# TensorE's fillers of the last stage: 256-column matmuls in place of transposes, and three more after the first tile

**Trace summary.** How to read it: one execution, slowest core, us unless ns; L and a number is a source line. 1 busy time by engine, 2 the same in 40 slices (tenths; PEclk the granted TensorE clock), 3 DMA queues, 4 the chain that set the end, 5 groups by cost and what they waited for, 6 DMA issues and landing times.

```text
span 251.3 us, 5830 instructions; the slowest of 8 cores (246.6 to 251.3 us)
## 1 busy us (share of the span) xinstructions
PE 222.1 (88%) x2131; PEld 175.8 (70%) x2131; DVE 185.0 (74%) x620; ACT 157.9 (63%) x431; POOL 104.0 (41%) x148
## 2 busy tenths in 40 slices
PE   0584999899999999999999996399998989999695
PEld 0334688688888888888887874387666877859663
DVE  4268838887888989999898874459935999626912
ACT  3135449888888899888889852097848303543210
POOL 0050508989598648978653003100051440420400
PEclk9996899999999999999999999799999999999955
DMA  6999362024220272212000002100000000000000
GB/s 126 276 264 298 114 148 77 10 68 141 91 86 1 83 209 69 65 63 62 7 1 3 4 0 66 71 4 0 3 0 0 0 3 1 0 3 0 3 0 21
DMA packets 7875, 15.33 MB, mean 61 GB/s; under 512 B 1440, under 2 KB 4768, under 8 KB 7840
## 3 DMA queue, kind: packets, MB, share of 16 engines
q1 hardware_dynamic: 7840, 14.89, 20.7%
HBM read 14.75 MB, written 0.13 MB: 59 GB/s over the span
## 4 chain that ended last, share of the span: by engine, by line
PE 62%; DVE 16%; ACT 7%; issue 5%; DMA 4%; POOL 4%; SPq 1%; POOLq 0%; DVEq 0%
PE psT L1552 10%; PE psOK L1491 9%; PE psOK L1499 8%; PE psOK L1566 6%; PE psS L1536 5%; DMA arena<-wk 4%; PE psS L1749 3%; PE psOK L1749 2%; PE psT L1749 2%; PE psOK L1574 2%; DVE arena L1318 2%; PE psOK L1587 2%; DVE stat L932 2%; PE psS L1772 2%; PE psT L1468 2%
## 5 line engine op out<-in xcount | busy, mean ns | idle before, releaser
L741 ACT ACTIVATE arena<-arena 128x256 f32<-128x256 f32 x112 | 55.5, 500 | 0.7 <-DVE arena L1040 0.7
L1040 DVE CUSTOM_DVE_ANT_0 arena<-psS,arena 128x256 f32<-128x256 f32 x128 | 46.5, 419 | 4.0 <-issue 4.0
L529 POOL TENSOR_TENSOR cl<-arena,ch 128x256 fp32r<-128x256 f32 x32 | 24.8, 807 | 38.8 <-DVE ch L986 38.8
L749 ACT COPY arena<-psT 128x512 f32<-128x512 f32 x64 | 33.7, 578 | 2.4 <-PE psT L1552 2.4
L1552 PE MATMUL psT<-cst,arena 128*128 128x128 f32 x256 | 33.3, 273 | 0.5 <-ACT arena L749 0.5
L1552 PEld LDWEIGHTS psT<-cst,arena 128*128 128x128 f32 x256 | 29.2, 140 | 3.1 <-ACT arena L749 0.8
L1468 PE MATMUL psT<-cst,arena 128*128 128x128 f32 x32 | 7.2, 391 | 18.6 <-DVE arena L944 10.4
L741 ACT ACTIVATION_READ_ACCUMULATOR arena<-arena 128x1 f32 x112 | 21.5, 192 | 0.0
L592 POOL TENSOR_TENSOR arena<-arena,cst 128x256 f32<-128x256 f32 x16 | 9.8, 615 | 28.1 <-DVE arena L1046 27.9
L1566 PE MATMUL psOK<-arena 128*32 128x128 f32 x512 | 20.6, 279 | 0.0
L1499 PE MATMUL psOK<-wvh,ch 128*128 128x256 f32 x64 | 19.9, 310 | 0.0
(11 more groups left out here) (242 smaller groups left out, 564.9 us busy)
## 6 DMA issues: line engine op xcount, KB each, us to landing
arena<-ctx_tail SPq DMA_DIRECT2D x8, 512.0 KB, 3.9
win_then_head<-mask_head SPq DMA_DIRECT2D x8, 384.0 KB, 4.3
arena<-mask_tail SPq DMA_DIRECT2D x8, 256.0 KB, 7.3
X<-x SPq DMA_DIRECT2D x4, 256.0 KB, 6.3
win_then_head<-winT SPq DMA_DIRECT2D x1, 1024.0 KB, 12.6
arena<-wqkv SPq DMA_DIRECT2D x1, 768.0 KB, 4.5
late_weights<-woutT SPq DMA_DIRECT2D x1, 512.0 KB, 16.1
arena<-wq SPq DMA_DIRECT2D x1, 256.0 KB, 7.2
```

Source lines behind the costliest of these rows:

```text
L529: low_part = pool.tensor_tensor(cl[h][:, c, cols], ctx_t[h][:, c, cols], ch[h][:, c, cols].bitcast(F32), ALU.subtract)
L741: act.activation(SM[g % 2][:, k, :], SM[g % 2][:, k, :], ACT.Exp, bias=least(g, k), scale=-1.0, accum_out=sums[:, g % 4, k:k + 1]).then_in ...
L749: act.copy(PT[g % 2][:, 2 * h:2 * h + 2].rearrange("p k t q -> p (k t q)"), psT[h][:, :]).then_inc(pt_ready, 1)
L1040: dve.tensor_tensor_reduce(SM[g % 2][:, k, :], ps_s[k][:, TAIL * (g % 2):TAIL * (g % 2) + TAIL], msk_b[s % 2][:, TAIL * j:TAIL * j + TAIL] ...
```

**Old kernel.**

| what | value |
|---|---|
| time, median of 3 runs | 252.43 us (252.18 to 253.0) |
| the profiled execution, its own time | 253.1 us |
| its span, slowest core (core 4) | 251.3 us |
| spans of the 8 cores | 246.6 to 251.3 us |
| mean granted clock of the 8 cores | 0.955 to 0.972 |
| PE busy | 222.1 us (88%) |
| DVE busy | 185.0 us (74%) |
| ACT busy | 157.9 us (63%) |
| POOL busy | 104.0 us (41%) |

**Reference program.**

```python
x = x + xattn(layernorm(x), ctx, ctx, mask, ...)      # 16 heads of 16, 1024 keys
x = x + ssm(layernorm(x), W_in, conv_w, ...)
x = x + ffn(layernorm(x), g_info, W_qkv, W_proj, b_proj)

def ffn(x, ...):                                      # x is (16, 64, 256), 16 heads of 16
    q, k, v = split(x @ W_qkv)
    pos = ...                                         # a mask over the tokens, from q and g_info
    logits = einsum('bqhd,bkhd->bhqk', q * scale, k)
    x_pos, x_neg = masked_attn(pos), masked_attn(~pos)    # softmax(logits where mask) @ v
    reg_out = (x_pos[:, :5] + x_neg[:, :5]) * 0.5         # the first five tokens see both
    tok_out = where(pos, x_pos[:, 5:], x_neg[:, 5:])
    return concat(reg_out, tok_out) @ W_proj + b_proj
```

**Change tried.** The 56 transposes become 14 matmuls of the identity with 256 columns of the projection's weights, and the 9 become 4. Three such matmuls are added between the turn of the small first tile and the wait for the second tile; they write the PSUM bank of the tile after that.

```diff
-        WARM = 56
-        WARM_3 = 9
+        WARM, WARM_TURN = 14, 3
+        WARM_3 = 4
...
-            for _ in range(WARM):
-                pe.transpose(ps_p3[0][:, 0:P], ident, ident)
+            def keep_busy(times, ps):
+                for _ in range(times):
+                    pe.matmul(ps[:, 0:D], ident, wp_s[:, 0, :], start=True, stop=True)
+
+            keep_busy(WARM, ps_p3[0])
 
             pe.wait_ge(v3_ready, 1)
             for k, (rows, pairs) in enumerate(TILES_3):
+                if k == 1:
+                    keep_busy(WARM_TURN, ps_p3[1])
                 pe.wait_ge(pn3_ready[k], 1)
...
-            for _ in range(WARM_3):
-                pe.transpose(ps_p3[0][:, 0:P], ident, ident)
+            keep_busy(WARM_3, ps_p3[0])
             pe.wait_ge(o3_ready, 1)
```

**Forecast.** From the second tile's turn on, TensorE at half clock was taken to bound the end. Savings of 2.31 us (weighting) and 1.04 us (projection) make 3.35 us; 252.43 - 3.35 gives 249.1 us, range 248.2 to 251.9 us.

**Outcome.** New time over old: 0.9924, so faster.

The changed kernel takes 250.91 us (median of 16 runs, 249.71 to 252.19); the kernel before, timed beside it, takes 252.5 us (251.8 to 254.88). The ratio is 0.9924, 95% interval 0.9901 to 0.9947: 0.8% faster. The medians are over all runs, while the ratios leave out the few slow ones, in which some cores ran at a lower clock than the rest.

The account below looks back on a forecast made before the run.

Parts of the forecast that it names:

- its lesser case: At the second tile's weighting: if the clock falls in the middle of it, some 1.5 to 2 us of saving are left.
- the new fillers fit: Before the second tile: 14 filler matmuls take 6.3 us like the 56 transposes; three more, 1.35 us, fit the 1.60 us wait.
- the weighting shrinks from 4.62 to 2.31 us: Second tile's weighting on TensorE: at full clock it takes 2.31 us in place of 4.62.
- the likeliest outcome is that the clock does not fall: TensorE from the second tile's turn on: with only some 0.3 us idle the clock holds, saving 3.35 us.
- its four fillers take 1.8 us and hide behind the merging: Before the projection: four fillers take 1.8 us at full clock, hidden behind VectorE's merging of 2.3 us.
- its way to a slower kernel: Last fillers before the projection: the clock falls all the same, four fillers last 3.9 us, and the time is 254.0 us.

**Why the prediction was right in direction and only about half realised.**

The prediction was 249.1 us (range 248.2 to 251.9), a saving of 3.35 us; measured were 250.91 us, 1.59 us below the kernel before (1.94 us in a second session). That lies where the prediction put its lesser case, "if the clock falls in the middle of the weighting, some 1.5 to 2 us are left"; but the fall came mostly after the weighting, so that this size fits is partly luck.

**The main cause: the three fillers after the first tile keep TensorE's clock up through the weighting.** Before, TensorE waited there for GpSimd, 1.60 us (the hole, in what follows), after 0.36 us already in front of the single record of the first tile's turn:

```profile
236.41 0.26 PE L1896 MATMUL psS<-cst,arena 80*128 80x80 f32 x1 [0.36 <-DVE arena L1429]
```

The granted clock then fell to 0.50 (1.2 GHz) on all eight cores, 0.9 to 2.4 us after the second tile's turn began. With the three fillers the wait is 0.27 us. The clock then fell 4.3 to 4.9 us after the turn began, just behind the end of the weighting at 4.1 us, or not at all: in two profiled executions no core lost it before, and the weighting shrank from 4.62 to 2.77 us. (In a third, of a kernel whose code differs only behind the weighting, three of eight cores lost it 0.6 us before the weighting's end.) With the three taken out and the rest of the change left in, all eight cores fell again and the kernel was 0.4% slower than before (1.0011 to 1.007). With nothing but 12 transposes put into the hole of the old kernel it was 0.52% faster (0.31 to 0.72%). So it is the place that counts. The kind of filler shows no effect: with the nine transposes kept at the end and all fillers ahead of it turned from transposes into matmuls, the kernel took 253.33 us beside 253.23 us with the transposes.

**Right: the new fillers fit.** The prediction took 0.45 us for a filler matmul, so that 14 would end when the 56 transposes did and three would fit into the wait. They took 6.21 us against 6.28 us, and 0.44 us each; TensorE still waited for the first tile, 0.42 us where it had waited 0.36.

**Mis-sized: "the weighting shrinks from 4.62 to 2.31 us".** It took 2.77 us at full clock, 0.46 us more. Each of the two parts of a group of weighting matmuls (four of 64x32, one of 64x128 weights) takes 0.35 us from its start to the next at 2.4 GHz (240.62 - 240.27 in the changed kernel) and 0.58 us at 1.2 GHz (240.22 - 239.64 before), a factor of 1.7 and not 2:

```profile
239.64 0.65 PE L1909 MATMUL psOK<-arena 64*32 64x128 f32 x8
240.22 0.64 PE L1912 MATMUL psOK<-arena 64*128 64x40 f32 x2
```

About 0.12 us of each doesn't go with the clock, an estimate from those two numbers (twice 0.35 less 0.58). The projection did nearly halve, from 2.08 to 1.13 us. A core that held the clock therefore saved 10.35 - 7.53 = 2.8 us against the slowest core before, not 3.35.

**Failed: "the likeliest outcome is that the clock does not fall", and "its four fillers take 1.8 us and hide behind the merging".** On four of eight cores (three of eight in another execution) the clock fell within 0.8 us of the weighting's end. There the four last fillers ran at 1.2 GHz, up to 3.4 us to the projection's start against 2.24 us of merging, and pushed the projection back by up to 1.1 us. It then ran at full clock in 1.11 us on that core, and partly still at half clock on the others, in 1.22 to 1.72 us. All of them needed 8.65 us from the second tile's turn to the end, and so such a core saved 10.35 - 8.65 = 1.7 us. The time is that of the slowest core. In the first profiled execution the two slowest (250.2 and 250.0 us) were both cores that had fallen; in the second the slowest had held. Of the 16 runs, nine had a slowest core with a mean granted clock of 0.964 to 0.973, and their median is 251.1 us; the other seven, at 0.978 or 0.979, have 250.1 us. The distance of 1.0 us is close to the 1.1 us of a fall, so the measured saving is probably a mixture of both outcomes; the mean clocks don't show where the clock fell, and this stays an argument.

**Why it falls there.** The 20 small weighting matmuls (64 rows by 32 or 128 columns of weights, 40 records) show PE 100% busy but don't hold the clock as well as full ones do. Issued twice, without a pause, they lost it on eight of eight cores, 2.3 to 5.7 us in; with a full matmul of 256 columns ahead of each of their four groups it held on eight of eight. Which property of them matters, the rows or columns of the array left unused or the short streams of 128 and 40 columns, no run separates. The prediction named the small matmuls only as its way to a slower kernel. In fact they cost part of the gain: the last fillers did overrun, as it said there, but the weighting before them had kept the full clock on most cores, and the kernel was still faster.

**What was not the cause: the overrun by itself.** With the last four fillers turned back into nine transposes, no overrun was left, but on most fallen cores the projection took 2.07 us in place of about 1.1, and the ratio was 0.9937 (0.9917 to 0.9957), against 0.9924 and 0.9937 of the changed kernel on another chip. A fall cost 1.1 us with the four matmuls (8.65 - 7.53) and 0.6 to 1.2 us with the nine transposes (8.08 to 8.72).

**What to carry to other kernels.**

A hole just ahead of TensorE's last stretch can cost more than its length, because what is behind it may run at half clock; here 1.60 us of waiting cost up to 2.8 us. Fill the hole where it lies, with whatever fits before the wait's end. Small matmuls that use part of the array may not keep the clock even when the busy share reads 100%, as the doubled weighting showed, so look at the granted clock of each core, not at the busy row. Size fillers that stand ahead of a real matmul for the lower clock as well: the four at the end took 2.0 us on a held core and 3.6 us on a fallen one. Don't halve a row for a doubled clock: measure what part of it scales. And profile more than one execution before a count of fallen cores is taken for a property of the kernel: the same code up to the weighting's end gave 0, 0 and 3 of eight.

**What the runs showed of the hardware that was not expected.**

- Transposes held the full clock. The granted clock stayed at 1.00 (2.4 GHz) through the 56 transposes of 6.28 us before the change, as the window of core 4 over them shows (columns as in the other windows), and with 12 transposes in the hole six cores kept it to the end of the weighting and three to the end of the projection. The Trainium skill, "TensorE: Matmul & The Clock Gate", section "Part 4: PE-mode transpose", says that transposes don't count as busy in the same way and don't bring on the full clock. As to holding a clock that is already up, the measurement differs from it, and the measurement decides; no run here shows f32 transposes raising the clock from idle with nothing else beside them.

```profile
229.80:236.00 6.20, 6.20 (x58) 6.01 (x56) 6.03 (x16) 0.94 (x2) 1.50 (x1) 1.00 0.00 0
```

- A fully busy PE lost its clock. With the weighting doubled, the busy share was 1.00 from 242 us on and the granted clock went from 1.00 to 0.50 at about 245.6 us. The Trainium skill, "TensorE: Matmul & The Clock Gate", section "HAM oscillation — how this bites in real kernels", describes loss of the clock by idle gaps between bursts of matmuls. The hole of 1.60 us before the change, and its return without the three fillers, led to a loss on eight of eight cores each time, which agrees in kind, though the gaps of the kernel described there are longer. The doubled weighting shows a loss with no gap at all for 2.3 to 5.7 us.
- A filler of full size costs 0.44 us among its like, but 0.63 us between groups of small matmuls. The Trainium skill, "TensorEngine Tiling (Array Packing)", section "Tiling Modes", says that a change of the tiling mode drains TensorE. The extra 0.19 us fits that; no run here separates it from other costs of the switch.
